# FFN weights read in six halves across the attention steps, x in three parts with masking per batch, weight magnitudes summed on ScalarE

### What does this kernel compute?

```python
def cond(x, mask, Wq, Wo):                      # attention
    q = transpose(x, (0, 2, 1)) @ Wq.T           # used as q, k and v
    scores = scale * einsum('bhqd,bhkd->bhqk', qh, qh)
    logits = (scores * cmask + (1.0 - cmask) * NEG) * rmask
    ctx = softmax(logits) @ qh
    return transpose(ctx @ Wo.T, (0, 2, 1))

def weight_quant(w):
    scale = 1.0 / clip(mean(abs(w)), EPS, None)
    return clip(round(w * scale), -1.0, 1.0) / scale

gate, up = bit_linear(a, w_gate), bit_linear(a, w_up)
out = x + bit_linear(subln(up * square(relu(gate)), subln_weight), w_down)
```

### What was edited?

The gate weight is no longer read ahead of the pipeline: all six halves are read by one table, one half in each of steps 0 to 5. All three sums of magnitudes are taken on ScalarE, at the start of steps 2, 4 and 6, and the sum on VectorE and its early total on TensorE go. x of batches 2 to 7 is read in two parts instead of one, behind the first stores of projections, the masks of batches 2 and 3 move behind the mask row of batch 0, and GpSimd masks these batches one at a time.

```diff
@@ -124,7 +124,7 @@
         def attn_out(b):
             return psum[:, 6 if b == B - 1 else 5, 0:T]
 
-        x_in = [sem(f"x_in{n}") for n in range(3)]
+        x_in = [sem(f"x_in{n}") for n in range(4)]
         mask_in = [sem(f"mask_in{n}") for n in range(3)]
         mask_bt_in = sem("mask_bt_in")
         wq_in = sem("wq_in")
@@ -255,14 +255,10 @@
             sp.dma_start(wq[:, :], wq_t).then_inc(wq_in, DMA)
             sp.dma_start(mask_bt[:, :], mask).then_inc(mask_bt_in, DMA)
             sp.dma_start(x_all[:, 1, :], x[1]).then_inc(x_in[1], DMA)
-            load_weight(0, wg_t, 0)
-            load_weight(0, wg_t, 1)
-            sp.dma_start(x_all[:, 2:B, :], x[2:B].rearrange("b d t -> d b t")).then_inc(x_in[2], DMA)
-
             sp.wait_ge(mask_rows_done, 2)
             sp.dma_start(mask_image, mask_rows[:, :, :]).then_inc(mask_stored, DMA)
             store_parts(0)
-            load_masks(1, 2, 4)
+            sp.dma_start(x_all[:, 2:4, :], x[2:4].rearrange("b d t -> d b t")).then_inc(x_in[2], DMA)
 
             sp.wait_ge(mask_stored, DMA)
             sp.wait_ge(stack_ones_done, 4)
@@ -270,16 +266,18 @@
                 load_stack(0, g)
             store_parts(1)
             load_mask_row(0)
-            load_masks(2, 4, B)
+            load_masks(1, 2, 4)
             for g in range(2):
                 load_stack(1, g)
+            sp.dma_start(x_all[:, 4:B, :], x[4:B].rearrange("b d t -> d b t")).then_inc(x_in[3], DMA)
+            load_masks(2, 4, B)
             sp.dma_start(wo[:, :], wo_t).then_inc(wo_in, DMA)
 
             def place_max(b, c):
                 sp.wait_ge(mrow_done, 2 * b + c + 1)
                 sp.dma_start(stack[b % 2][KZ + 1:KL, c, MOV, :, :], max_row[c][:, :]).then_inc(mrow_in[c], DMA)
 
-            late_weights = {1: (1, wu_t, 0), 2: (1, wu_t, 1), 3: (2, wd_t, 0), 4: (2, wd_t, 1)}
+            late_weights = {0: (0, wg_t, 0), 1: (0, wg_t, 1), 2: (1, wu_t, 0), 3: (1, wu_t, 1), 4: (2, wd_t, 0), 5: (2, wd_t, 1)}
             for s in range(B + 1):
 
                 if s >= 1:
@@ -309,7 +307,7 @@
             def project(far, b):
 
                 if far is not None:
-                    pe.wait_ge(xm_done, 3 if 2 <= far < 4 else 4 if far >= 4 else far + 1)
+                    pe.wait_ge(xm_done, far + 1)
                     if far > 0:
                         pe.wait_ge(part_done[2], far)
                 elif b is not None:
@@ -432,11 +430,11 @@
                         times_v(prev, 0, h - 5)
                     if h == 6 and old is not None:
                         turn_ctx(old)
-                        if s in (3, 5):
-                            sum_up(s // 2)
+                        if s in (2, 4, 6):
+                            sum_up(s // 2 - 1)
                     if h == 7 and old is not None:
-                        if s in (3, 5):
-                            pe.wait_ge(w_mean_done, s // 2 + 1)
+                        if s in (2, 4, 6):
+                            pe.wait_ge(w_mean_done, s // 2)
                         out_proj(old)
 
             pe.wait_ge(ident_done, 1)
@@ -449,7 +447,6 @@
                 subtract_part(far, 0)
                 subtract_part(far, 1)
             pe.wait_ge(ones_done, 1)
-            sum_up(0)
             scores(0, 0)
             step(0)
             pe.wait_ge(v_ones_done, 2)
@@ -603,8 +600,8 @@
                 for part in range(3):
                     take_part(far, part)
             for s in range(B + 1):
-                if s in (3, 5):
-                    sum_abs(s // 2)
+                if s in (2, 4, 6):
+                    sum_abs(s // 2 - 1)
                 step(s)
 
             def copy_x(b):
@@ -697,8 +694,8 @@
                 b = s if s < B else None
                 old = s - 2 if s >= 2 else None
                 for h in range(HEADS):
-                    if h == 7 and s in (3, 5):
-                        mean_abs(s // 2)
+                    if h == 7 and s in (2, 4, 6):
+                        mean_abs(s // 2 - 1)
                     if b is not None:
                         row_max(b, h)
                     if h == 3 and b is not None:
@@ -713,9 +710,6 @@
             dve.memset(ones[:, :], 1.0).then_inc(ones_done, 1)
             dve.wait_ge(wq_in, DMA)
             dve.tensor_copy(wq_dh[:, :, :], wq[:, :].rearrange("p (h d) -> p d h", h=HEADS)).then_inc(wq_dh_done, 1)
-            dve.wait_ge(w_in[0], 2 * DMA)
-            dve.tensor_reduce(w_sums[:, 0:1], w_raw[:, 0, :], AX_X, ALU.add, apply_absolute_value=True).then_inc(w_summed, 1)
-            mean_abs(0)
             for s in range(B):
                 step(s)
 
@@ -856,11 +850,10 @@
                 pool.memset(v_sb[p][:, :, :, DK:VW].rearrange("p k h d -> p (k h) d"), 1.0).then_inc(v_ones_done, 1)
             pool.memset(consts[:, 0:1], -0.5).then_inc(zeroed, 1)
             pool.memset(consts[:, 1:2], I * LN_EPS).then_inc(zeroed, 1)
-            pool.wait_ge(x_in[2], DMA)
-            pool.wait_ge(mask_in[1], DMA)
-            masked_x(2, 4)
-            pool.wait_ge(mask_in[2], DMA)
-            masked_x(4, B)
+            for n, first in ((2, 2), (2, 3), (3, 4), (3, 5), (3, 6), (3, 7)):
+                pool.wait_ge(x_in[n], DMA)
+                pool.wait_ge(mask_in[n - 1], DMA)
+                masked_x(first, first + 1)
             for w in range(3):
                 ternary(w)
 
```

### What does the profiler show before the change?

How to read it: one execution, slowest core, us unless ns; L and a number is a source line. 1 busy time by engine, 2 the same in 40 slices (tenths; PEclk the granted TensorE clock), 3 DMA queues, 4 the chain that set the end, 5 groups by cost and what they waited for, 6 DMA issues and landing times.

```text
span 172.2 us, 2855 instructions
## 1 busy us (share of the span) xinstructions
PE 122.1 (71%) x882; PEld 67.9 (39%) x886; DVE 119.3 (69%) x241; ACT 103.3 (60%) x205; POOL 68.2 (40%) x106
## 2 busy tenths in 40 slices
PE   0361948999979699696999999753696456763273
PEld 0121515656554365363555444311443323332141
DVE  0150797577646976457586824399999999999951
ACT  2130124678787587874677787887378666785220
POOL 2862089000000930008600001088658596686700
PEclk9999995699999999998799999999659995699555
DMA  5997880365636626426022002000000000000000
GB/s 123 310 276 201 268 253 25 107 221 182 211 118 215 202 63 212 147 94 188 17 92 95 6 30 93 0 2 4 2 16 15 30 0 30 30 8 30 30 30 30
DMA packets 16223, 17.24 MB, mean 100 GB/s; under 512 B 1344, under 2 KB 12112, under 8 KB 16208
## 3 DMA queue, kind: packets, MB, share of 16 engines
q1 hardware_dynamic: 16208, 17.06, 32.1%
HBM read 12.26 MB, written 4.73 MB: 99 GB/s over the span
## 4 chain that ended last, share of the span: by engine, by line
PE 50%; DVE 19%; issue 12%; DMA 8%; ACT 7%; SPq 2%; DVEq 0%; ACTq 0%
PE psum L352 9%; PE psum L364 9%; PE psum L339 9%; PE psum L508 4%; DVE y_round L776 4%; PE psum L486 4%; DVE act L752 3%; PE psum L320 3%; DMA w_raw<-wd_t 3%; PE psum L323 3%; ACT y_int_t L635 2%; PE psum L400 2%; DMA wq<-wq_t 2%; PE psum L496 2%; PE psum L385 2%
## 5 line engine op out<-in xcount | busy, mean ns | idle before, releaser
L660 DVE TENSOR_REDUCE neg_max<-psum 128x2 f32<-128x512 f32 x64 | 42.7, 687 | 24.2 <-PE psum L339 24.0
L537 ACT ACTIVATE probs<-psum 128x512 f32<-128x512 f32 x64 | 37.4, 593 | 14.3 <-PE psum L352 13.7
L339 PE MATMUL psum<-stack 96*128 96x256 bf16 x128 | 27.4, 304 | 4.9 <-DMA stack<-image 4.0
L352 PE MATMUL psum<-stack 99*128 99x256 bf16 x128 | 26.4, 293 | 2.6 <-ACT probs L537 2.6
L879 POOL TENSOR_TENSOR acts_g<-act,gain 128x1024 f32<-128x1024 f32 x8 | 18.8, 2349 | 12.3 <-DVE act L752 5.6
L828 POOL TENSOR_SCALAR w_raw<-w_raw,w_scale 128x2048 f32<-128x2048 f32 x3 | 5.9, 1975 | 41.8 <-DVE w_scale L694 41.8
L884 POOL TENSOR_TENSOR tok<-tok 128x1 f32<-128x1 f32 x40 | 11.6, 290 | 25.0 <-DMA gain<-subln 21.1
L364 PE MATMUL psum<-probs,v_sb 128*32 128x256 f32 x256 | 20.7, 398 | 0.0
L508 PE MATMUL psum<-w_int,y_int_t 128*128 128x256 bf16 x64 | 11.7, 345 | 10.3 <-ACT y_int_t L635 10.3
L486 PE MATMUL psum<-w_int,x_int_t 128*128 128x512 bf16 x60 | 17.4, 439 | 1.4 <-ACT x_int_t L614 0.9
L339 PEld LDWEIGHTS psum<-stack 96*128 96x128 bf16 x128 | 13.2, 108 | 9.4 <-DMA stack<-image 5.1
(11 more groups left out here) (73 smaller groups left out, 195.0 us busy)
## 6 DMA issues: line engine op xcount, KB each, us to landing
stack<-image SPq DMA_DIRECT2D x32, 192.0 KB, 2.8
image<-zt SPq DMA_DIRECT2D x16, 128.0 KB, 2.8
image<-zt SPq DMA_DIRECT2D x8, 192.0 KB, 2.8
w_raw<-wg_t SPq DMA_DIRECT2D x2, 512.0 KB, 5.5
w_raw<-wu_t SPq DMA_DIRECT2D x2, 512.0 KB, 5.2
w_raw<-wd_t SPq DMA_DIRECT2D x2, 512.0 KB, 5.1
out<-out_sb SPq DMA_DIRECT2D x8, 128.0 KB, 1.7
x_all<-x SPq DMA_DIRECT2D x1, 768.0 KB, 8.0
```

The costliest lines, as they stand in the source:

```text
L339: mm = pe.matmul(SC[h % 2][:, q * T:(q + 1) * T], two[0:KZ, STAT, h % HH, q * P:(q + 1) * P], two[0:KZ, MOV, h % HH, :], start=True, stop= ...
L352: mm = pe.matmul(LG[h % 2][:, k * T:(k + 1) * T], two[0:KL, STAT, h % HH, k * P:(k + 1) * P], two[0:KL, MOV, h % HH, :], start=True, stop= ...
L537: act_e.activation(probs[:, h, :, :].rearrange("p k q -> p (k q)"), LG[h % 2], ACT.Exp, scale=SCALE).then_inc(probs_done, 1)
L660: dve.tensor_reduce(neg_max[:, h, :], SC[h % 2].rearrange("p (q k) -> p q k", q=TT), AX_X, ALU.max, negate=True).then_inc(max_done, 1)
```

### How fast was the old version?

| | us |
|---|---|
| median of 3 runs | 176.9 |
| lowest and highest | 174.58, 179.14 |
| the profiled execution | 173.95 |
| its span in the trace | 172.2 |

### Faster or slower?

New time over old: 1.0488, so slower.

| | before | after |
|---|---|---|
| median, us | 176.57 | 182.86 |
| lowest and highest, us | 174.58, 179.14 | 181.81, 185.16 |
| profiled execution, us | 173.95 | 182.4 |
| its span, us | 172.2 | 180.6 |

The changed kernel is slower: ratio 1.0488, 95% interval 1.0421 to 1.0555. The ratio compares the fast executions of both kernels alone, while the medians also hold slower ones. The feed-forward rounds did not change: their first multiplication moved from 108.01 to 116.21 us, 8.2 of the 8.4 us by which the span grew.

The account below looks back on a forecast made before the run. Bound where the change acts by chains through TensorE's fixed order, with ScalarE and VectorE close behind in the attention steps. The start's 1.1 us and the steps' 3.1 us sum to about 4.2 us: 181.0 us, between 176.2 and 184.8.

Parts of the forecast that it names:

- 1.1 for the start: Start: about 3.2 us lost to a later mask, less 1.7 and 0.4 us given back; a loss of about 1.1 us.
- 3.1 for one more weight in the steps: Attention steps: one more ScalarE sum, 1.2 us, and one more weight's integer passes, 1.9 us; 3.1 us together.
- the passes: Attention steps: GpSimd's integer passes of one weight, priced at 1.9 us from stretches of 11.3 and 9.4 us.
- The baseline of 9.4 us: Attention steps: distance of the value projections from step 1 to 2, 9.4 us, taken as having no weight work.
- The projection of batch 2: Start: waits for a later mask, going from 18.95 to about 22.2 us; about 3.2 us more.
- VectorE's small operation: Start: a small subtraction, 1.92 us in collision with GpSimd's integer passes instead of about 0.2; 1.7 us given back.
- The first scores: Start: the path to them shortens little with the gate weight taken out; 0.4 us given back.
- Nothing in the feed-forward rounds got shorter: Feed-forward rounds: no gain forecast there.
- the way to the other side: Mask lands early, start gains 1.5 us, ScalarE sum hides in TensorE's time: about 175 us; no chance of its own.

### Why was the prediction half right?

The forecast said slower, 181.0 us; it came out slower, 182.86 us. But the change was forecast as 2.3% and measured as 4.9%. The two times lie closer than the changes because the sum was added to the median of 176.9 us, while the profiled execution before took 173.95 us. In the profiles the time up to the feed-forward rounds grew by 8.2 us where the sum had 4.2: 1.1 for the start and 3.1 for one more weight in the steps. Measured were 1.9 and 6.3 us. A stretch, below, reaches from the value projection of one step to that of the next.

- **The main cause: the gate weight's handling moved from the start, where it was nearly free, into the attention steps.** With its reading, sum and passes alone put back, and the late masks kept, the kernel took 175.06 us: ratio 1.0115 in place of 1.0488. In the profiles the rounds then started at 108.53 us, against 116.21 us after the change and 108.01 before. With only x and the masks put back as before they started at 113.56 us. But the ratio of that run was 1.0147: in the times either part put back gives back most, the parts don't add up, and their shares are not settled.
- **The step that failed: the price of one more weight in the steps, 3.1 us, left out TensorE's clock.** The forecast took the passes from the stretch from step 3 to 4, which ran at full clock, 11.27 us. In the changed kernel the first integer pass of each weight on GpSimd holds a small VectorE cast for 1.5 us, TensorE is idle 1.67 us, and behind that gap the granted clock falls to 1.2 GHz for over 3 us, which makes the stretch 12.8 us. Before, one such fall; after, three. The two full stretches with passes grew by 1.56 and 1.51 us against the 11.27, the third by 0.77 us against its like at full clock, and the piece behind it by 0.56 us; less the 1.56 us of the one fall before, that is 2.8 us of the missing 4.0. With TensorE kept busy in the gaps by multiplications that nothing uses, and VectorE held as long, the clock stayed at full behind 3 of 3, and two of these stretches took 11.44 and 11.28 us. The sign stood in the profile before: the stretch from step 5 to 6 took 12.29 us at a clock of 0.86.
- **Without the clock that price came out near the forecast, but of other parts, which is luck: 8.2 - 1.9 for the start - 2.8 for the clock leaves 3.5 us.** With the gate read late, ScalarE waited 0.92 us for its second half. The passes at full clock cost 1.2 us, not 1.9: with the gate's passes cut to 64 of 2048 columns, the stretch from step 2 to 3 took 10.04 us against 11.27. The other 1.4 us, the sum and what shifted between the steps, were not measured apart. The baseline of 9.4 us misled: it is the stretch from step 1 to 2, which holds less work, and it lay partly at the lower clock (0.86).
- **The start: 1.1 us forecast, 1.9 us measured.** The projection of batch 2 came at 21.64 us where 22.2 was forecast, and VectorE's small operation, held for 1.92 us by GpSimd before, was no longer held, as forecast. The first scores came 0.7 us earlier (15.85 for 16.56 us) where 0.4 was forecast. Missed: the row of maxima that the first logits need took 3.1 us to land, and TensorE waited 0.86 us for it. What held it up stays open: it was issued while the gate's first half and the last x and masks were being read, but with the gate read ahead of the pipeline again TensorE still waited 0.74 us, and with x and the masks put back 1.49 us; with the gate's handling all put back it did not wait.
- **The rest held.** Nothing in the feed-forward rounds got shorter, and the way to the other side (a start 1.5 us better, a sum that hides) did not come.

The Trainium skill, "SBUF — State Buffer", "Who interferes with whom", says that VectorE's casts can enter a mode that needs the pair of ports shared with GpSimd, and that whichever of the two issues first holds the pair for its whole instruction while the other blocks; the trace agrees (the held cast ends at 51.22 us, GpSimd's pass at 51.18 us). "TensorE: Matmul & The Clock Gate" of the Trainium skill, "What's actually happening", says that the moment at which the clock rises varies from run to run of the same kernel; the profiles agree: in four that share the changed kernel's start, the pairs of score multiplications went from 0.63 to 0.38 us at about 32, 33, 34.5 and 34.5 us.

What stays open: where in the span the clock fell in the executions that were not profiled. Only its mean over each is known: 0.882 to 0.899 in the four of the changed kernel, 0.907 to 0.938 in the four with the gaps filled, which fits, but the 2.8 us are one profile's against others'.

### What carries over to other kernels?

Before work is moved from a cold start into a busy stretch, price it from a step at full clock that holds the same other work, and add what the gap that it makes may do to the clock. Look at the granted clock of every stretch that serves as a price, and at how long the same multiplications took in it: here one stretch of the profile before already showed the dear case. A read that is needed two steps later should be issued early enough to land ahead of its first reader: here ScalarE waited 0.92 us for half a weight.

### What did the runs show of the hardware?

The same gap of 1.67 to 1.68 us in the steps was followed by the 1.2 GHz clock in 11 of 16 cases over seven profiles: behind all three gaps of the changed kernel and the one before, behind none of two with the gate's handling all put back. So the gap's length alone does not decide it. Each fall of the changed kernel cost 1.3 to 1.6 us in its profile.

The granted clock of a profile can miss a slow part. At the start of the changed kernel pairs of score multiplications took 0.63 us up to about 34.5 us with the granted clock given as 1.00; the same pairs took 0.63 us where it was given as 0.50, and 0.38 us in the steps at 1.00.
